# A running-maximum softmax over one gather of the edge rows in three graph-attention layers

## The chip, the cores and the metric

The program runs on one core of a Trainium2 chip, in one launch. The metric is the device time of one execution in microseconds (us). The core's engines each work an instruction list of their own, in order, and meet through semaphores: TensorE (PE), VectorE (DVE), ScalarE (ACT), GpSimd (POOL) and SyncE (SP, which issues DMAs here).

## The reference, cut to what matters

Four blocks follow each other, each with a layer norm ahead of it and a residual sum behind it: three one-head GATv2 layers, a mixture of experts, a two-layer four-head GAT, and a second mixture of experts. Only the first block is touched. There are 1250 nodes of 512 features and 20,000 edges; each node has an edge to itself besides, whose attributes are the mean of those that come in.

```python
for k in range(3):
    xl = x @ Wl[k] + bl[k];  xr = x @ Wr[k] + br[k];  ef = ea2 @ We[k]
    m = leaky_relu(xl[src2] + xr[dst2] + ef, 0.2)
    logit = m @ att[k]
    mx = segment_max(logit, dst2)                 # over the edges of a destination
    ex = exp(logit - mx[dst2])
    alpha = ex / (segment_sum(ex, dst2)[dst2] + 1e-16)
    h = segment_sum(xl[src2] * alpha[:, None], dst2) + b_out[k] + x
    x = relu(layer_norm(h) * gamma[k] + beta[k])
```

## The kernel before, in words

**Tiling.** The nodes lie in NT = 10 tiles of 128. The edges are sorted by destination tile and padded to TILES = 176 tiles of 128 slots; two neighbouring tiles form a super (NSUP = 88), and all edges of a super end in one node tile, whose number is `nidx`. A slot keeps its source row, its destination within the node tile and two attributes. `Oht` holds the transposed one-hot matrix of each tile's destinations. A row of the table `xl_d[k]` in DRAM has 514 columns that count: the 512 of xl, its product with 0.2 att (column 512) and a one (column 513), whose weighted sum is the softmax's denominator.

**A layer**, in the order of the code, each stage a loop of STEPS = 22 steps of UN = 8 tiles:

1. *Own rows.* PE and DVE make the logits of the ten node tiles (`ring_logits`, L1275, L1277).
2. *Logit pass.* POOL gathers a tile's source rows into one of eight places (`gathers`, L639; an index column per tile, two gathers per super). PE forms xr at the edges and the edge term in a PSUM bank: three bf16 products with the one-hot (L980) and one (L982); every fourth tile adds the gathered row by an identity product too (L986). DVE adds the gathered row (L1289; not in every fourth tile), takes the product of relu and att with its row sum in one operation (L1292), and copies column 512 (L1297), which frees the place.
3. *All logits.* Three DVE operations over 186 columns finish them (L1462 on), and `split` cuts them into three bf16 parts.
4. *Maximum pass.* PE transposes 16 tiles' logits (L869), ACT copies them out of PSUM (L745), PE spreads them over a bank masked by the one-hot (L861, L862, L880), and DVE takes the maximum over each super (`maxima`, L1321). Then `node_maxima` and `to_supers` make the maximum of each node and spread it to the supers.
5. *Sum pass.* POOL gathers all rows again into the same eight places, released by PE's sums. Per step PE puts the maxima at the edges (L851), DVE takes logit minus maximum (`exponents`, L1344, L1346, L1349), ACT the exponential (`weights`, L714), DVE the one-hot matrices with the weights in them (`weigh`, L1491, one operation per tile). PE sums the rows of a super in f32 (L1004 for 512 columns, L1005 for two), in two pairs of banks by turns, and DVE adds them to the node tile's rows in `xlx` (L1508), which stand there already multiplied by the own edge's weight (L1484).
6. *End.* DVE divides by the sum, adds the root term and makes the layer norm (L1516 to L1545).

**Order.** Every list is written out by hand. Within an engine an instruction whose semaphore isn't there yet holds all behind it. `do(...)` counts a DVE operation and `settle()` waits until DVE's operations so far have ended; it stands between small operations that depend on each other. On SP's queue the loads of gamma and beta of a layer stand behind `s_wez`, the end of that layer's weight preparation, and the reload of x behind the end of the first layer's sums.

## Time and profile before

| what | value |
|---|---|
| median of 3 runs | 4719.33 us (4717.93 to 4721.15) |
| the profiled execution | 4718.42 us |
| its span, first to last instruction | 4716.6 us |
| mean granted clock of TensorE | 0.888 of full speed |
| PE busy | 3666.9 us (78%), 13956 instructions |
| DVE busy | 2353.0 us (50%), 5618 instructions |
| POOL busy | 1386.3 us (29%), 1519 instructions |
| ACT busy | 638.2 us (14%), 1211 instructions |
| DMA | 499.56 MB, mean 106 GB/s |

Busy time is without waits. PE and the weight loads (PEld) overlap. The granted clock is a share of 2.4 GHz: 0.5 is the lower of its two levels. In a group of instructions, `out<-in xcount | busy, mean ns of one | idle before, releaser` is the busy time, the mean duration and the idle time of the engine ahead of them, with what ended most of it. Timeline rows are start, duration, engine, line, operation, and in brackets the idle time before and what ended it; neighbours of one kind are put together (x2, x3).

### The profile page before, as it was taken

The page shows a single profiled execution, that of the slowest core. Times are in us where ns is not written, and L with a number is a line of the kernel's source. Part 1 is how long each engine was busy: PE and PEld are TensorE (multiplying, and loading weights), DVE is VectorE, ACT ScalarE, POOL GpSimd, SP SyncE. Part 2 cuts the span into 40 slices and gives each one's busy share as a digit, 9 for nine tenths or more (in the row PEclk, how much of TensorE's full clock was granted, in tenths as well). Part 3 has the DMA queues.
Part 4 walks back from the last instruction along what each step waited for, and adds up shares of the span by engine and source line. Part 5 has one row for each costly group of instructions (what it writes and reads, how often), then busy time and mean ns, then how long its engine had stood idle before and what let it go on. Part 6 is the DMA issues. An engine that isn't in the chain of part 4 may idle for free.

```text
span 4716.6 us, 53699 instructions
## 1 busy us (share of the span) xinstructions
PE 3666.9 (78%) x13956; PEld 2034.2 (43%) x14051; DVE 2353.0 (50%) x5618; ACT 638.2 (14%) x1211; POOL 1386.3 (29%) x1519
## 2 busy tenths in 40 slices
PE   6016488897788897788895599999674996598898
PEld 2013233354333354333353477777433652464444
DVE  6036688555688555787556111111247633663233
ACT  0015300000000000000000011111033630462000
POOL 5740077274277274276373200000100000000000
PEclk9569899698899698898797799999887998899799
DMA  2010167176277275276274544455221011101001
GB/s 66 2 30 0 57 186 190 54 207 176 69 197 174 67 208 141 79 199 168 80 208 126 197 177 160 160 187 178 76 103 64 1 42 40 45 1 45 10 27 39
DMA packets 167940, 499.56 MB, mean 106 GB/s; under 512 B 27281, under 2 KB 32120, under 8 KB 167097
## 3 DMA queue, kind: packets, MB, share of 16 engines
q0 software_dynamic: 94560, 293.73, 23.6%
q1 hardware_dynamic: 73161, 201.62, 12.1%
q10 hardware_dynamic: 144, 3.28, 0.2%
q8 instruction: 39, 0.64, 0.1%
q14 instruction: 36, 0.29, 0.0%
HBM read 466.33 MB, written 32.03 MB: 106 GB/s over the span
## 4 chain that ended last, share of the span: by engine, by line
PE 47%; DVE 14%; issue 13%; DMA 11%; POOL 10%; ACT 3%; DVEq 1%; POOLq 0%; SPq 0%; ACTq 0%; PEldq 0%
PE PS L1049 10%; DMA XRT<-xl_d,idxr 9%; POOL XRT L639 5%; PE PS L1059 5%; PE PS L1106 5%; PE PS L1004 5%; POOL slots_d L607 4%; PE PS L1143 3%; PE PS L909 3%; PE PS L1150 3%; DVE RO L1686 2%; PE PS L945 2%; ACT RB L809 2%; PE PS L880 2%; PE PS L861 1%
## 5 line engine op out<-in xcount | busy, mean ns | idle before, releaser
L639 POOL DMA_INDIRECT XRT<-xl_d,idxr x1056 | 1028.9, 974 | 613.4 <-PE PS L1005 277.7
L1004 PE MATMUL PS<-XRT,RW 128*128 128x512 f32 x1056 | 587.6, 645 | 73.6 <-DMA XRT<-xl_d,idxr 49.6
L980 PE MATMUL PS<-XRT,RO 128*128 x1518 | 423.9, 387 | 39.0 <-issue 37.1
L1106 PE MATMUL PS<-RA,RB 128*128 128x257 f32 x1600 | 401.3, 396 | 60.7 <-DVE RB L1711 57.5
L1106 PEld LDWEIGHTS PS<-RA,RB 128*128 128x128 f32 x1600 | 289.1, 192 | 172.7 <-DVE RB L1711 100.7
L1508 DVE TENSOR_TENSOR RA<-RA,PS 128x514 f32 x264 | 182.4, 691 | 333.4 <-PE PS L1005 318.4
L1005 PEld LDWEIGHTS PS<-XRT,RW 128*128 128x128 f32 x1056 | 203.1, 192 | 256.8 <-issue 256.8
L1289 DVE TENSOR_TENSOR RW<-PS,XRT 128x512 f32<-128x512 f32 x396 | 263.1, 687 | 59.7 <-DMA XRT<-xl_d,idxr 37.8
L1637 DVE TENSOR_TENSOR RA<-XRT,PS 128x256 f32<-128x256 f32 x136 | 57.3, 421 | 458.4 <-ACT XRT L762 458.4
L980 PEld LDWEIGHTS PS<-XRT,RO 128*128 x1584 | 155.2, 98 | 302.1 <-issue 188.2
L1292 DVE SCALAR_TENSOR_TENSOR RW<-RW,RB 128x512 f32<-128x512 f32 x396 | 262.1, 686 | 0.0
L1049 PE MATMUL PS<-XRT,RW 128*128 128x256 f32 x1152 | 252.8, 382 | 1.3 <-ACT XRT L756 1.3
L1059 PE MATMUL PS<-XRT,RA 128*128 128x512 f32 x544 | 237.9, 595 | 3.9 <-DVE RA L1637 2.9
L1049 PEld LDWEIGHTS PS<-XRT,RW 128*128 128x128 f32 x1152 | 220.8, 192 | 35.5 <-issue 5.6
L1049 PE MATMUL PS<-XRT,RA 128*128 128x256 f32 x1024 | 222.3, 379 | 0.0
L607 POOL DMA_INDIRECT slots_d<-RO x160 | 191.7, 1198 | 61.0 <-issue 43.7
L1078 PE MATMUL PS<-RW,XRT 128*128 128x512 f32 x480 | 208.0, 593 | 1.6 <-ACT XRT L705 1.6
L909 PE MATMUL PS<-RW,XRT 128*128 128x512 f32 x480 | 209.2, 598 | 0.0
L1049 PEld LDWEIGHTS PS<-XRT,RA 128*128 128x128 f32 x1024 | 194.7, 190 | 29.7 <-issue 3.8
L982 PE MATMUL PS<-RW 128*128 128x512 bf16 x528 | 202.8, 384 | 2.3
L1004 PEld LDWEIGHTS PS<-XRT,RW 128*128 128x128 f32 x1056 | 161.0, 193 | 89.0 <-issue 64.5
L986 PE MATMUL PS<-XRT,cf 128*128 128x512 f32 x264 | 148.2, 643 | 64.9 <-DMA XRT<-xl_d,idxr 63.9
(295 smaller groups left out, 4658.4 us busy)
## 6 DMA issues: line engine op xcount, KB each, us to landing
XRT<-in_L_ffn_w_down SPq DMA_DIRECT2D x17, 2048.0 KB, 9.2
RW<-in_L_ffn_w_gate SPq DMA_DIRECT2D x9, 2048.0 KB, 9.9
RW<-in_L_ffn_w_up SPq DMA_DIRECT2D x9, 2048.0 KB, 14.5
XRT<-xl_d,idxr POOLq DMA_INDIRECT x1056, 3.7
RA<-in_L_ffn_w_gate SPq DMA_DIRECT2D x8, 2048.0 KB, 9.8
RA<-in_L_ffn_w_up SPq DMA_DIRECT2D x8, 2048.0 KB, 14.4
XRT<-m_d SPq DMA_DIRECT2D x16, 640.0 KB, 8.9
y_d<-RB SPq DMA_DIRECT2D x17, 512.0 KB, 9.6
```

The lines of the kernel that those rows point to most:

```text
L607: pool.indirect_dma_start(slots_d, bass.IndirectOffsetOnAxis(ap=sci[0:EP, 8 * h + j:8 * h + j + 1], axis=0), scr[0:EP, 32 * h + 4 * j:32 * ...
L639: pool.indirect_dma_start(ring[:, j, :], None, table, bass.IndirectOffsetOnAxis(ap=index, axis=0)).then_inc(s_g[q], 16)
L909: last = mmul(bank(2 * (n % 2) + side), xT[:, c, n * P:n * P + P], w[:, c, :], start=(c == 0), stop=(c == KC - 1))
L980: mmul(bank(u % 4), Oht[:, bass.ds((i * UN + u) * P, P)], xr3f[:, bass.ds(n * (3 * D) + b * D, D)], start=(b == 0), stop=False)
L1004: mmul(bank(2 * q), wring[:, u, :], ring0[:, u, 0:D], start=(j == 0), stop=(j == 1))
L1005: last = mmul(bank(2 * q + 1, 2), wring[:, u, :], ring0[:, u, D:D + 2], start=(j == 0), stop=(j == 1))
L1049: last = mmul(bank(2 * (b % 2) + side, SUP), wt[:, c, b * P:b * P + P], xgT[:, u, c, :], start=(c == 0), stop=(c == KC - 1))
L1059: last = mmul(bank(4 + j), hidden[:, hb, j * P:j * P + P], wd[u][:, hb, :], start=(hb == 0), stop=(hb == HB0 - 1))
L1078: last = mmul(bank(2 * (n % 2) + side), xTg[:, c, n * P:n * P + P], w[:, c, 512 * side:512 * side + 512], start=(c == 0), stop=(c == kc - 1))
L1106: last = mmul(bank(4 * (g % 2) + j, C + 1), wts[c % 3][:, j * P:j * P + P], hx4[:, s, h, :], start=(s == 0), stop=(s == NT - 1))
L1289: v.tensor_tensor(zr[:, (h + j) % 2, :], bank(j), ring0[:, 4 * h + j, 0:D], ALU.add).then_inc(s_zd, 1)
L1292: v.scalar_tensor_tensor(zr[:, (h + j) % 2, :] if j < 3 else junk, z, 0.0, att, ALU.max, ALU.mult, accum_out=Rt[:, bass.ds(i * UN + 4 * h ...
```

## The change

The three layers' logit pass, maximum pass and sum pass become one pass, `flow`, of steps c = 0 to 94 in the lists of ACT, PE and DVE. Super c's logits are made in step c, its weighted sum in step c + 7 (LAG). Four supers form a batch (BAT). The softmax's maximum is a running one: `Mrun` after a super is the maximum of its node tile's destinations so far, begun anew (`reset`) where a new node tile begins, and the node tile's sums are rescaled by exp(old maximum - new maximum) (`Af`) in the operation that adds a super's sums.

- POOL gathers each row once, into a ring of 24 places (SLOTS = 12 supers) in three regions of SBUF; a place is released by PE's weighted sum twelve supers earlier, and there is a semaphore for each of the twelve. It begins a layer after the weight preparation (`s_wez`) and after its own additions of b_out.
- PE, in step c: `preactivation(c)` as before, but in three banks by turns; then, by c mod 4, `transposed_logits` (0), `masked_logits` (1) or `maxima_at_edges` (2) of the batch before; then `weighted_sum(c - 7)`, four f32 products of 257 columns into banks 5 and 6, which wait for the merge before.
- DVE, in step c: the additions and logits of super c (no copy of column 512); `merge(c - 7)`, one operation that multiplies the node tile's sums by `Af` and adds both banks; then, by c mod 4, `finished_logits` of this batch (3), or `running_maxima` (1) or `exponents` (2) of the batch before. Ahead of the flow `own_logits` finishes the own edges' logits (`Lf`: for a node tile's first super the own logit, which begins its maximum).
- ACT, in step c: by c mod 4 the copy of the transposed logits (0), the exponential of `Af` (2), the exponential of the logits and a negated copy of it (3); then the weighted one-hots of super c - 7, which DVE made before: |iota - destination|, and relu(weight - weight x that), two operations per tile.
- The own rows aren't multiplied by a weight before; the first merge of a node tile does it.
- `split`'s first copy is a multiplication by 1.0. On SP's queue gamma and beta wait for the layer's last weighted sum, and x is loaded again after all three layers.

```diff
-GT = 16
+GT = 8
+BAT = 4
+BATCHES = NSUP // BAT
+SLOTS = 12
+LAG = 7
+LOOPS = (NSUP - SLOTS) // SLOTS
+TAIL = SLOTS * (LOOPS + 1)
+HS = 257
...
+def lin(i, per, c):
+    return c if i is None else i * per + c
+def span(i, per, c, n):
+    return slice(c, c + n) if i is None else bass.ds(i * per + c, n)
...
+ring = ([XRT[:, XW * u:XW * u + XW] for u in range(19)] + [RW[:, 1536 + XW * u:1536 + XW * u + XW] for u in range(3)]
+        + [RB[:, XW * u:XW * u + XW] for u in range(2)])
...
-        sp.wait_ge(s_wez, k + 1)
+        sp.wait_ge(s_pb, NSUP * (k + 1))
         for to, of in ((gamma, "L0_gnn_gamma"), (beta, "L0_gnn_beta")):
...
+    def gathers(k, table):
...
+        def supers(i, first, count):
+            for c in range(first, first + count):
+                b, at = c // BAT, c // BAT % 3
+                if c % BAT == 0:
+                    pool.wait_ge(s_idx, lin(i, SLOTS // BAT, BATCHES * k + b + 1))
+                if i is not None or c >= SLOTS:
+                    pool.wait_ge(s_pb, lin(i, SLOTS, NSUP * k + c - SLOTS + 1))
+                pool.sem_inc(s_pass, 1)
...
+                for j in range(2):
+                    u = 2 * c + j
+                    index = idxr[:, UN * at + u % UN:UN * at + u % UN + 1]
+                    pool.indirect_dma_start(ring[u % (2 * SLOTS)], None, table,
+                                            bass.IndirectOffsetOnAxis(ap=index, axis=0)).then_inc(s_g[c % SLOTS], 16)
+        indices(None, 0, 0)
+        supers(None, 0, SLOTS)
+        with pool.Fori(0, LOOPS) as i:
+            supers(i, SLOTS, SLOTS)
+        supers(None, TAIL, NSUP - TAIL)
...
+    # ACT
+    def flow(k):
+        def step(i, c):
+            b = c // BAT
+            per, at = SLOTS // BAT, BATCHES * k + b
+            if c % BAT == 0 and c >= BAT and b <= BATCHES:
+                act.wait_ge(s_lt, lin(i, per, at))
+                act.copy(lpT[0:3 * GT, :], bank(7, P)[0:3 * GT, :]).then_inc(s_ltc, 1)
+            if c % BAT == 2 and c >= BAT and b <= BATCHES:
+                act.wait_ge(s_as, lin(i, per, at))
+                act.sem_inc(s_apass, 1)
+                act.activation(Af[:, span(i, SLOTS, BAT * (b - 1), BAT)], Af[:, span(i, SLOTS, BAT * (b - 1), BAT)],
+                               ACT.Exp).then_inc(s_ax, 1)
+            if c % BAT == 3 and c >= BAT and b <= BATCHES:
+                w, neg = Wt[:, span(i, 2 * SLOTS, UN * (b - 1), UN)], Wn[:, span(i, 2 * SLOTS, UN * (b - 1), UN)]
+                act.wait_ge(s_we, lin(i, per, at))
+                act.sem_inc(s_apass, 1)
+                act.activation(w, w, ACT.Exp).then_inc(s_ex, 1)
+                act.wait_ge(s_ex, lin(i, 2 * per, 2 * at - 1))
+                act.sem_inc(s_apass, 1)
+                act.activation(neg, w, ACT.Copy, scale=-1.0).then_inc(s_ex, 1)
+                act.wait_ge(s_ex, lin(i, 2 * per, 2 * at))
+            if c >= LAG:
+                sup = c - LAG
+                if NSUP * k + sup >= 2:
+                    act.wait_ge(s_pb, lin(i, SLOTS, NSUP * k + sup - 1))
+                act.sem_inc(s_apass, 1)
+                for j in range(2):
+                    t = 2 * sup + j
+                    act.activation(wring[:, t % 4, :], iota, ACT.Abs, scale=-1.0,
+                                   bias=slots[:, span(i, 2 * SLOTS, t, 1), 1:2].rearrange("p t c -> p (t c)")).then_inc(s_ab, 1)
+                for j in range(2):
+                    t = 2 * sup + j
+                    act.wait_ge(s_ab, lin(i, 2 * SLOTS, TILES * k + t + 1))
+                    act.sem_inc(s_apass, 1)
+                    last = act.activation(wring[:, t % 4, :], wring[:, t % 4, :], ACT.Relu,
+                                          scale=Wn[:, span(i, 2 * SLOTS, t, 1)], bias=Wt[:, span(i, 2 * SLOTS, t, 1)])
+                last.then_inc(s_wb, 1)
...
+    # PE
+    def flow(k):
...
+        def transposed_logits(i, b):
+            pe.wait_ge(s_lp, lin(i, SLOTS // BAT, BATCHES * k + b + 1))
+            mmul(bank(7, P)[0:3 * GT, :], lp, identb, start=True, stop=True).then_inc(s_lt, 1)
+        def masked_logits(i, b):
+            for m in range(2):
...
+                    pe.wait_ge(s_ltc, lin(i, SLOTS // BAT, BATCHES * k + b + 1))
                 for j in range(4):
...
                 last.then_inc(s_mx, 1)
+        def maxima_at_edges(i, b):
+            pe.wait_ge(s_md, lin(i, SLOTS // BAT, BATCHES * k + b + 1))
+            for j in range(UN):
+                last = mmul(bank(7)[:, 256 + 3 * j:259 + 3 * j], onehots(i, UN * b + j, 1), mp[:, 3 * (j // 2):3 * (j // 2) + 3],
+                            start=True, stop=True)
+            last.then_inc(s_ae, 1)
+        def weighted_sum(i, c):
+            pe.wait_ge(s_wb, lin(i, SLOTS, NSUP * k + c + 1))
+            if NSUP * k + c:
+                pe.wait_ge(s_ac, lin(i, SLOTS, NSUP * k + c))
+            for j in range(2):
+                t = 2 * c + j
+                for half in range(2):
+                    last = mmul(bank(5 + half, HS), wring[:, t % 4, :], ring[t % (2 * SLOTS)][:, HS * half:HS * half + HS],
+                                start=(j == 0), stop=(j == 1))
+            last.then_inc(s_pb, 1)
+        def step(i, c):
+            if c < NSUP:
+                preactivation(i, c)
+            b = c // BAT - 1
+            if 0 <= b < BATCHES:
+                if c % BAT == 0:
+                    transposed_logits(i, b)
+                if c % BAT == 1:
+                    masked_logits(i, b)
+                if c % BAT == 2:
+                    maxima_at_edges(i, b)
+            if c >= LAG:
+                weighted_sum(i, c - LAG)
...
+    # DVE
+        do(v.tensor_scalar(dst3[0], src, 1.0, None, ALU.mult))
...
+    def own_logits():
+        own = Rt[:, TILES:COLS]
+        do(v.tensor_scalar(Eat, slots[:, :, 2], sm[:, 92:93], None, ALU.mult))
+        settle()
...
+        do(v.tensor_tensor(tmp880, own.unsqueeze(2).to_broadcast([P, NT, NSUP]), gneg[:, :, :], ALU.add))
+        settle()
+        do(v.tensor_reduce(Lf, tmp880.rearrange("p n s -> p s n"), AX.X, ALU.max))
+        settle()
+        do(v.tensor_tensor(Lf, Lf, later, ALU.add))
+        do(v.memset(Mrun[:, 0:1], -BIG))
+        settle()
...
+    def flow(k):
+        def logits(i, c):
...
+            if c % 2 == 0:
+                add(1)
                 for j in range(2):
+                    dve.wait_ge(s_zd, lin(i, apt, added + j + 1))
+                    logit(j, zr[:, j ^ (c // 2 % 2), :])
+            else:
+                dve.wait_ge(s_z, lin(i, 2 * SLOTS, done + 2))
+                logit(1, bank((2 * c + 1) % 3))
+                dve.wait_ge(s_zd, lin(i, apt, added + 1))
+                logit(0, zr[:, c // 2 % 2, :])
+        def finished_logits(i, b):
+            at = span(i, 2 * SLOTS, UN * b, UN)
+            dve.wait_ge(s_st, lin(i, 2 * SLOTS, COLS * k + NT + UN * (b + 1)))
...
+                do(v.scalar_tensor_tensor(r, r, 1.0 - SLOPE, al, ALU.mult, ALU.add))
+            settle()
+            do(v.tensor_tensor(Rt[:, at], Rt[:, at], Eat[:, at], ALU.add))
+            settle()
+            split([lp[:, GT * p:GT * p + GT] for p in range(3)], Rt[:, at], lrest)
+            v.tensor_copy(sm[:, 0:1], sm[:, 1:2]).then_inc(s_lp, 1)
+        def running_maxima(i, b):
+            at, at1 = span(i, SLOTS, BAT * b, BAT), span(i, SLOTS, BAT * b + 1, BAT)
+            for m in range(2):
+                dve.wait_ge(s_mx, lin(i, 2 * SLOTS // BAT, 2 * (BATCHES * k + b) + m + 1))
+                do(v.tensor_reduce(Ms[:, span(i, SLOTS, BAT * b + 2 * m, 2)], bank(3 + m).rearrange("p (s t) -> p s t", s=2), AX.X, ALU.max))
+            settle()
+            do(v.tensor_tensor(Ms[:, at], Ms[:, at], Lf[:, at], ALU.max))
+            settle()
+            do(v.tensor_tensor_scan(Mrun[:, at1], reset[:, at], Ms[:, at], Mrun[:, span(i, SLOTS, BAT * b, 1)], ALU.add, ALU.max))
+            settle()
+            mps = mp.rearrange("p (s b) -> p s b", b=3)
+            split([mps[:, :, p] for p in range(3)], Mrun[:, at1], mrest)
+            v.tensor_copy(sm[:, 0:1], sm[:, 1:2]).then_inc(s_md, 1)
+            do(v.tensor_tensor(pv, Mrun[:, at], reset[:, at], ALU.add))
+            settle()
+            do(v.tensor_tensor(pv, pv, Lf[:, at], ALU.max))
+            settle()
+            v.tensor_tensor(Af[:, at], pv, Mrun[:, at1], ALU.subtract).then_inc(s_as, 1)
+        def exponents(i, b):
+            at = span(i, 2 * SLOTS, UN * b, UN)
+            dve.wait_ge(s_ae, lin(i, SLOTS // BAT, BATCHES * k + b + 1))
+            do(v.tensor_reduce(Wt[:, at], PS[:, 7 * 512 + 256:7 * 512 + 256 + 3 * UN].rearrange("p (t b) -> p t b", b=3), AX.X, ALU.add))
+            settle()
+            do(v.tensor_tensor(Wt[:, at], Rt[:, at], Wt[:, at], ALU.subtract))
+            settle()
+            v.tensor_scalar(Wt[:, at], Wt[:, at], 0.0, None, ALU.min).then_inc(s_we, 1)
+        def merge(i, c):
+            n = dve.value_load(nidx[0:1, span(i, SLOTS, c, 1)], min_val=0, max_val=NT - 1)
+            sums = RA[:, bass.ds(n * XW, D + 2)].rearrange("p (h c) -> p h c", h=2)
+            if c % BAT == 0:
+                dve.wait_ge(s_ax, lin(i, SLOTS // BAT, BATCHES * k + c // BAT + 1))
+            dve.wait_ge(s_pb, lin(i, SLOTS, NSUP * k + c + 1))
+            if NSUP * k + c:
+                dve.wait_ge(s_ac, lin(i, SLOTS, NSUP * k + c))
+            v.scalar_tensor_tensor(sums, sums, Af[:, span(i, SLOTS, c, 1)],
+                                   PS[:, 5 * 512:7 * 512].rearrange("p (h c) -> p h c", h=2)[:, :, 0:HS],
+                                   ALU.mult, ALU.add).then_inc(s_ac, 1)
+        def step(i, c):
+            if c < NSUP:
+                logits(i, c)
+            if c >= LAG:
+                merge(i, c - LAG)
+            if c % BAT == BAT - 1 and c < NSUP:
+                finished_logits(i, c // BAT)
+            b = c // BAT - 1
+            if 0 <= b < BATCHES:
+                if c % BAT == 1:
+                    running_maxima(i, b)
+                if c % BAT == 2:
+                    exponents(i, b)
...
+        own_rows(k)
+        own_logits()
+        flow(k)

```

(Indentation is cut by eight columns. `s_we`, `s_as`, `s_lp`, `s_md`, `s_mx` and `s_ac` are DVE's and PE's signals to each other and to ACT: weights' exponents, rescale factors' exponents, finished logits, maxima, masked logits, merges. All three lists run twelve steps written out, six times twelve in a loop, and the rest written out.)

## Rows read from the trace of the kernel before

**Rows 1.** The chain that ended last, by line, shares of the whole span.
```profile
PE PS L1049 10%; DMA XRT<-xl_d,idxr 9%; POOL XRT L639 5%; PE PS L1059 5%; PE PS L1106 5%; PE PS L1004 5%; POOL slots_d L607 4%; PE PS L1143 3%; PE PS L909 3%; PE PS L1150 3%; DVE RO L1686 2%; PE PS L945 2%; ACT RB L809 2%; PE PS L880 2%; PE PS L861 1%
```

**Rows 2.** Stretches: length, busy of PE, PEld, DVE, ACT, POOL, clock, DMA share, GB/s.
```profile
588.00:826.00 238.00, 206.59 (x769) 82.57 (x791) 201.81 (x568) 0.00 (x0) 174.69 (x189) 0.98 0.71 187
826.00:906.00 80.00, 69.66 (x276) 22.34 (x277) 39.54 (x63) 4.13 (x12) 8.01 (x10) 0.52 0.10 27
911.00:1141.00 230.00, 206.02 (x860) 115.95 (x860) 117.32 (x334) 5.66 (x22) 164.76 (x189) 0.98 0.73 193
2700.00:2720.00 20.00, 20.00 (x94) 17.62 (x94) 2.19 (x6) 2.04 (x6) 0.00 (x0) 1.00 0.26 88
```

**Rows 3.** The page's groups: the gathers of all three layers.
```profile
L639 POOL DMA_INDIRECT XRT<-xl_d,idxr x1056 | 1028.9, 974 | 613.4 <-PE PS L1005 277.7
```

**Rows 4.** Timeline of POOL in the first sum pass: one gather.
```profile
1126.85 0.94 POOL L639 DMA_INDIRECT XRT<-xl_d,idxr  x1 [0.30 <-issue]
```

**Rows 5.** Timeline of DVE: layer 0's last own row, last sum and norm.
```profile
587.52 0.69 DVE L1277 SCALAR_TENSOR_TENSOR RW<-RW,RB 128x512 f32<-128x512 f32 x1
...
1143.63 0.69 DVE L1508 TENSOR_TENSOR RA<-RA,PS 128x514 f32 x1 [2.42 <-PE PS L1005]
...
1159.14 1.42 DVE L1533 SCALAR_TENSOR_TENSOR RA<-RA,mv,RB 128x512 f32<-128x512 f32 x2
```

**Rows 6.** Timeline of PE: two tiles of the logit pass; masks of the maximum pass.
```profile
680.37 0.82 PE L980 MATMUL PS<-XRT,RO 128*128 x3
...
681.25 0.81 PE L980 MATMUL PS<-XRT,RO 128*128 x3
...
843.06 0.61 PE L861 MATMUL PS<-RO,cb 128*128 x1
...
844.57 0.30 PE L869 MATMUL PS<-cb,RW 128*48 128x128 bf16 x1
```

**Rows 7.** Timeline of DVE: logit pass, then a step's exponents in the sum pass.
```profile
680.12 1.28 DVE L1289 TENSOR_TENSOR RW<-PS,XRT 128x512 f32<-128x512 f32 x2
681.31 0.68 DVE L1292 SCALAR_TENSOR_TENSOR RW<-RW,RB 128x512 f32<-128x512 f32 x1
...
681.92 0.69 DVE L1292 SCALAR_TENSOR_TENSOR RW<-RW,RB 128x512 f32<-128x512 f32 x1
...
1009.32 0.18 DVE L1344 TENSOR_REDUCE RW<-PS 128x24 f32 x1
1009.65 0.17 DVE L1346 TENSOR_TENSOR RW<-RW  x1
1009.85 0.18 DVE L1349 TENSOR_SCALAR RW<-RW  x1
```

**Rows 8.** Groups of DVE by form: the maxima.
```profile
L1321 DVE TENSOR_REDUCE Mx<-PS 128x512 f32 x132 | 91.3, 691 | 118.3 <-PE PS L880 118.3
```

**Rows 9.** Groups of ACT by form.
```profile
L806 ACT ACTIVATE RO<-XRT,al 128x384 f32<-128x384 f32 x104 | 62.4, 600 | 0.0
L806 ACT ACTIVATE RO<-XRT,al 128x512 f32<-128x512 f32 x56 | 39.6, 708 | 14.9 <-DMA XRT<-m_d 14.6
...
L714 ACT ACTIVATE RW<-RW x66 | 13.8, 209 | 625.7 <-DVE RW L1349 625.7
L734 ACT COPY RW<-PS 128x128 bf16 x44 | 12.0, 272 | 0.0
...
L711 ACT ACT_TABLE_LOAD x3 | 3.8, 1283 | 0.1
```

**Rows 10.** Timeline of PE in the logit pass: a wait for a gather.
```profile
769.38 1.13 PE L986 MATMUL PS<-XRT,cf 128*128 128x512 f32 x2 [1.77 <-DMA XRT<-xl_d,idxr]
```

**Rows 11.** Two stretches of the logit pass, around that wait.
```profile
765.00:770.00 5.00, 3.23 (x14) 1.27 (x12) 3.64 (x11) 0.00 (x0) 3.78 (x5) 1.00 0.74 187
770.00:775.00 5.00, 4.66 (x14) 1.69 (x13) 3.05 (x9) 0.00 (x0) 3.92 (x6) 0.66 0.77 220
```

**Rows 12.** DMA issues: KB each, median us from issue to landing.
```profile
XRT<-x_d SPq DMA_DIRECT2D x1, 2560.0 KB, 8.7
```

More of the change, by code:

```diff
@@ L47 @@
 CHUNKS1 = H * len(PASSES) * NT
[L48 to L51 removed]
+assert TILES % UN == 0 and KC == 4 and NSUP % BAT == 0 and BAT * 2 == GT and SLOTS % BAT == 0
 IDENT, IOTA, TRI, ONES = 0, P, 2 * P, 3 * P
@@ L230, in build @@
         wsel = RW[:, 1792:2048].bitcast(BF16)
-        bl, br, att = (RB[:, 512 * k:512 * k + 512] for k in range(3))
+        bl, br, bout, att = (RB[:, 512 * k:512 * k + 512] for k in range(4))
         we0, we1 = bl, br
         gamma, beta = bl, br
-        bout = RB[:, 1536:2048]
         xrf, junk, small = bank(4), bank(5), bank(7)
         xr3f = RT[:, 5120:12800].bitcast(BF16)
-        Mx = sb("Mx", [P, H, NSUP])
+        first = sb("first", [P, 4, NSUP])
+        reset, later, Ms = first[:, 0, :], first[:, 1, :], first[:, 2, :]
         Lal = sb("Lal", [P, COLS])
+        Eat = Lal[:, 0:COLS]
         esp = sb("esp", [P, 12, 32], BF16)
@@ L364, in build @@
         s_pass = sem("s_pass")
-        s_g = [sem(f"s_g{q}") for q in range(4)]
-        s_slotA = sem("s_slotA")
+        s_g = [sem(f"s_g{q}") for q in range(SLOTS)]
         s_apass = sem("s_apass")
@@ L706, in keep_wide @@
                                    bank(banks[g % 2]).rearrange("p (c t) -> p c t", c=4), func).then_inc(s_tpc, 1)
-            def weights(nth, w):
-                act.wait_ge(s_we, (STEPS + 1) * nth + 1)
-                act.activation(w[:, TILES:COLS, :], w[:, TILES:COLS, :], ACT.Exp).then_inc(s_ex, 1)
-                with act.Fori(0, STEPS) as i:
-                    act.wait_ge(s_we, i + (STEPS + 1) * nth + 2)
-                    act.activation(w[:, bass.ds(i * UN, UN), :], w[:, bass.ds(i * UN, UN), :], ACT.Exp).then_inc(s_ex, 1)
+            def flow(k):
[35 more added lines that the diff above has]
+                        last.then_inc(s_wb, 1)
+                for c in range(SLOTS):
+                    step(None, c)
+                with act.Fori(0, LOOPS) as i:
+                    for c in range(SLOTS, 2 * SLOTS):
+                        step(i, c)
+                for c in range(TAIL, NSUP + LAG):
+                    step(None, c)
@@ L892, in _ @@
+                for c in range(SLOTS):
+                    step(None, c)
+                with pe.Fori(0, LOOPS) as i:
+                    for c in range(SLOTS, 2 * SLOTS):
+                        step(i, c)
+                for c in range(TAIL, NSUP + LAG):
+                    step(None, c)
             pe.wait_ge(s_const, 32)
@@ L1009, in _ @@
-                with pe.Fori(0, STEPS - 1) as i:
-                    sums(i, True)
-                sums(STEPS - 1, False)
+                flow(k)
             transposed(3 * NT, 1, 3, hin_block)
@@ L1340, in exponents @@
-            def exponents(i, nth, to, logits, w):
-                at = bass.ds(i * UN, UN)
-                dve.wait_ge(s_md, i + STEPS * nth + 1)
-                do(v.tensor_reduce(w[:, at, :], at_edge(to, w.shape[2]), AX.X, ALU.add))
-                settle()
-                do(v.tensor_tensor(w[:, at, :], logits[:, at, :], w[:, at, :], ALU.subtract))
-                settle()
-                v.tensor_scalar(w[:, at, :], w[:, at, :], 0.0, None, ALU.min).then_inc(s_we, 1)
-            def node_maxima(tmp, parts, whole, own, heads):
-                for hd in range(heads):
-                    do(v.tensor_tensor(tmp, Mx[:, hd, :].unsqueeze(1).to_broadcast([P, NT, NSUP]), gneg[:, :, :], ALU.add))
+                    split([lp[:, GT * p:GT * p + GT] for p in range(3)], Rt[:, at], lrest)
@@ L1362, in _ @@
+                for c in range(SLOTS):
+                    step(None, c)
+                with dve.Fori(0, LOOPS) as i, S.loop(i, LOOPS, STEPS_IN_BODY):
+                    for c in range(SLOTS, 2 * SLOTS):
+                        step(i, c)
+                for c in range(TAIL, NSUP + LAG):
+                    step(None, c)
             for k in range(3):
@@ L1465, in _ @@
-                settle()
-                v.scalar_tensor_tensor(Rt, slots[:, :, 3], sm[:, 93:94], Rt, ALU.mult, ALU.add).then_inc(s_L, 1)
-                dve.wait_ge(s_L, k + 1)
-                group = lambda r: r.rearrange("p (g j) -> p g j", j=GT)
-                of = lp0.rearrange("p (g b j) -> p g b j", b=3, j=GT)
-                split([of[:, :, b, :] for b in range(3)], group(Rt[:, 0:TILES]), group(lrest0))
-                v.tensor_copy(sm[:, 0:1], sm[:, 1:2]).then_inc(s_lp, 1)
-                with dve.Fori(0, STEPS // 2) as i:
-                    for u in range(2):
-                        maxima(i * 2 + u, HALVES * k, 1, 2 * u, 2)
```

317 lines of the change are left out of this document (96 added, 221 removed).

## The prediction

> **What bounds the kernel now.** I read the page's chain first, then its slices, then the stretches of the first layer, then lines and the timeline of one step in each. By line the chain has the layers' gathers with 9% as transfers and 5% as POOL's issues, the sums' products (L1004) with 5%, and the maximum pass's (L861, L880) with 3% [rows 1]: a fifth of the span and more hangs on the three layers. In layer 0 three stretches follow each other: the logit pass (238 us), the maximum pass (80 us) and the sum pass (230 us) [rows 2]. In the first and the third POOL issues 176 gathers each (1056 in all [rows 3]) at about 1.25 us (0.95 us plus 0.3 us between two [rows 4]), so 10 us per step of eight; PE is 87 to 90% busy beside it. From the end of the own rows to the last sum layer 0 takes 1144.3 - 588.2 = 556 us [rows 5]; the pattern occurs three times, within 4 us, 557 us on the mean. All of this is replaced.
>
> **The change, part by part.** *Removed:* the maximum pass, the second 176 gathers of a layer, and the 80 us in which the clock stood at 0.52. POOL is no bound after it: 176 x 1.25 = 220 us per layer, asked for twelve supers ahead.
>
> *Moved:* each super (256 edge slots, two tiles) now passes through logits, batch work for four supers and, seven supers later, its weighted sum. By work alone a round of four supers costs:
> - PE: eight tiles at 0.88 (681.25 - 680.37), two f32 products of 512 columns at 0.85, sixteen f32 products of 257 at 0.43 (94 passes of 256 columns in 20 us, two per product), masks about 2.2. Sum 17.8 us [rows 2, 6].
> - DVE: per super one and a half additions and two logits, 2.25 (0.64 and 0.61 each where they follow each other [rows 7]), 0.69 per rescaled sum [rows 5], two reductions at 0.69 [rows 8], 21 small operations. A small one starts 0.33 or 0.20 us after the one before it [rows 7]; I take 0.25. Sum 18.4 us.
> - ACT: four weight operations per super, some 7 us in all.
>
> *Added waits decide, because every engine works its list in order.* ACT's step first waits for the batch's product of that step (the transposed logits in step 0 of four, the rescale factors in step 2, the exponents in step 3) and only then makes the weights of super c-7, although those depend on older data in two of three cases. PE sums c-7 last in its step; DVE merges c-7 *before* it starts the batch work of the step. So the batch work of one step is followed by ACT, PE's sum and the merge before the next batch work starts. One round, in order:
> 1. After the merge of step 1: two reductions 1.4, ten small operations to the rescale argument 2.5. 3.9.
> 2. ACT: exponential 0.21, four weight operations 1.45 with a wake-up 0.1; PE: 0.1, four products 1.72, 0.3 until DVE starts. 3.9.
> 3. Merge 0.69, three small operations 0.75. 1.45.
> 4. ACT: exponential, negated copy and wake-ups 0.75, weights 1.45; PE 2.1. 4.3.
> 5. Merge 0.69, finished logits, eight small 2.0. 2.7.
> 6. PE transposes 0.4; ACT copies 0.27, makes weights 1.45, wakes 0.1; PE sums 1.8. 4.0.
> 7. PE goes on with the next super's two tiles and the direct product 2.6, the masks 1.6 (1.51 per four tiles at the lower clock, about 0.8 at the upper [rows 6]), and the sum that DVE waits for 2.0. 6.2.
> 8. Merge 0.7.
>
> Sum 27.2 us per round. DVE's logits and PE's other tiles lie beside steps 2, 4 and 6. The weights are two operations with a pointer and two with two pointers on 128 columns; before there are none. From below: 0.27 each (a 128-column copy); from above 0.39, worked out from 0.60 at 384 columns less two of the steps to 512 (0.107) [rows 9]. I take 1.45 for four, nearer the upper row, which has a pointer too, and subtract its overlap; bounds 1.1 and 1.7. With small operations at 0.20 to 0.33 as well, a round at the full clock lies between 25.1 and 29.7 us.
>
> *The clock.* At 769.4 PE had waited 1.77 us for a gather [rows 10]; the stretch behind it was granted 0.66 after 1.00, so two thirds of those 5 us went at 1.2 GHz [rows 11]. In each round PE stands still longer: about 4 us in step 2 (for the maxima, then, after 0.4 us of work, for the weights) and about 2 us in steps 3 and 0. One such fall takes 1.7 us of PE's work, two take 3.4; without any it is 0, and if all is at 1.2 GHz PE's part of the chain (four sums, the tiles and masks of step 7: 11.2 us) doubles. I take 2.5, between one and two falls. A round is 29.7 us.
> The Trainium skill ("TensorE: Matmul & The Clock Gate", section "HAM oscillation — how this bites in real kernels") says that an engine that waits between its groups of matmuls goes back to half rate each time and starts the next group slow. The rows agree that it happens; by the rule in full it is the third rival below.
>
> *Beside the rounds:* before the flow DVE computes own logits per super: two operations of 880 columns and six small ones, about 5 us; below 2 if only small ones counted, above 8. Filling and draining add 8 us to 22 rounds (four supers of logits before the first batch 13, seven supers behind the last 41, less the round of 30 that these replace and 16 for the first sums, which don't exist yet). Layer: 22 x 29.7 + 8 + 5 = 666 us against 557, so +109, and +327 in three.
>
> *Costed at nothing:* the later gamma and beta and, in the third layer, x behind them on SP's queue. They are issued after the last sum and are needed 15 us later (1159.1 against 1143.6 + 0.7 [rows 5]); a load of x's size lands in 8.7 us after about 2 us of issues [rows 12]. Without that cover it is at most 10 us once, and it can't help. POOL waits for the end of the weight preparation and for its own ten additions; DVE spends 13 us on own rows and 5 on own logits after that, which hides the first gathers; otherwise 4 us per layer. The copy turned into a multiplication is 0.69 from PSUM either way.
>
> Span 4716.6, execution 4718.4 against a median of 4719.3: 4718.4 + 327 = 5045 us.
>
> **The rivals.**
> - *Overlap as the lag of seven suggests (faster).* If the engines run ahead of each other, the busiest one sets the time: 22 x 18.4 + 30 + 5 = 440 us per layer, -117, so 4367. For it: PE is already at 90% in the sum pass with one step of lead. Against it: ACT's waits stand ahead of its weights, the sums have one accumulator (two banks) and the merge stands ahead of the batch work. The sign turns at (557 - 13)/22 = 24.7 us per round, a little below my lower bound at the full clock: part of the steps must overlap for the loss to end.
> - *Rounds in series, but the clock stays up.* For it: in the logit pass PE is at work 207 of 238 us and the stretch was granted 0.98 [rows 2]. Then 22 x 27.2 + 13 = 611, +54 per layer: 4881.
> - *Rounds in series with the clock down almost throughout.* For it: the maximum pass, 0.52 with PE almost always at work. Against it: in step 7 PE works for over 5 us without a stop, and where it never stops, in 2700 to 2720, the clock stands at 1.00 [rows 2]. 22 x 38.4 + 13 = 858, +301: 5621.
> - *Table loads.* One takes 1.28 us [rows 9]. If the exponential and the weights' functions change tables, four loads per round lie on the chain, 5.1 us, +113 per layer: 5384. The Trainium skill ("ScalarE: Activation LUTs", section "Table sets: the hidden batching unit") says that abs and relu stand in every set; by that there is none. No run here shows abs.
>
> **How the numbers follow.** Forecast 5045 with chance 0.55, its own range 4930 to 5190 (falls 1.7 to 3.4 and half of the bounds of the small costs: rounds of 27.9 to 31.8). Clock up 0.21, overlap 0.14, clock down 0.05, table loads 0.02, others 0.03. The 80% range is 4770 to 5330: rounds of 25.5 (clock up, small costs near their lower bounds) to 34 (half of PE's chain at the lower clock, small costs above). It leaves out overlap, clock down and table loads. Faster and slower count from 0.2%, 9 us, about what a measurement here can tell from none. Faster: overlap and a little of the others, 0.17; same 0.03; slower 0.80.
>
> **What would show it.** Right: DVE's idle time ended by PE's weighted sums in every super, some 1.5 us each; PE's idle time ended by ACT's weights and DVE's maxima; ACT's weights starting right behind its batch operation; four supers in 27 to 31 us; a granted clock of 0.8 to 0.9 in the flow; 528 gathers with POOL mostly waiting for sums. Wrong: supers at 4.6 us with PE or DVE over 95% busy (overlap); a clock of 0.98 (the second rival) or near 0.5 (the third); loads of tables in the flow; small operations at 0.4 us, which would put a round above 30 at the full clock; idle time ended by gathers.

## The result and the profile after

| | before | after |
|---|---|---|
| median of 4 runs | 4718.63 us | 5099.59 us (5094.74 to 5101.85) |
| span of the profiled execution | 4716.6 us | 5092.8 us |
| own rows to last sum, layers 0, 1, 2 | 556.1, 559.9, 555.3 us | 684.3, 685.9, 682.1 us |

The ratio is 1.081 [1.079, 1.082]: slower, as forecast, by 381 us where 327 were forecast. The three layers hold all of it: 3 x (684.1 - 557.1) = 381.

The chain by line, for [rows 1]: the gathers are gone from it, and the weighted sums (L954) and ACT's weights (L760) stand in it.
```profile
PE PS L1093 9%; PE PS L954 5%; PE PS L1103 5%; PE PS L1150 5%; PE PS L1187 3%; PE PS L1194 3%; DVE RO L1736 2%; ACT RB L862 1%; PE PS L1160 1%; DVE RB L1761 1%; DVE RO L1723 1%; DVE RO L1755 1%; ACT RW L760 1%; PE PS L916 1%; DVE first L1406 1%
```
The gathers, for [rows 3] (the part of the ring in XRT): POOL's waits for sums (740 us) are nearly twice its work (403).
```profile
L651 POOL DMA_INDIRECT XRT<-xl_d,idxr x423 | 402.9, 953 | 852.4 <-PE PS L954 740.1
```
The stretch of each layer, columns as in [rows 2]. PE has 498 busy us in layer 0 and DVE 367, as much as before to 13 and 4 us (485.63 and 363.48 in 588 to 1144); POOL fell from 347 to 161, and ACT rose from 10 to 151, since the weighted one-hots are its work now. No engine has more than three quarters of the stretch: what the stretch gained, 128 us, is waiting on PE and DVE, part of it for ACT's new work.
```profile
588.00:1272.00 684.00, 498.33 (x1958) 287.04 (x1958) 367.40 (x1078) 150.77 (x442) 160.59 (x185) 0.85 0.24 65
1409.00:2095.00 686.00, 497.32 (x1958) 286.68 (x1958) 367.48 (x1080) 151.10 (x442) 161.12 (x185) 0.86 0.25 65
2232.00:2914.00 682.00, 493.59 (x1958) 284.90 (x1957) 367.33 (x1079) 151.10 (x442) 160.62 (x185) 0.86 0.24 65
```
The waits in layer 0 (engine, line waited, what for: us in total, times, longest) name the ring that was forecast: DVE's merge (L1440) waits for PE's sum, PE's sum for ACT's weights (L760), ACT for DVE's maxima and exponents (L1419, L1429) and for PE's transposed logits (L925), and PE for DVE's maxima (L1414).
```profile
ACT RW L736 <- DVE RW L1419: 272.9, 21, 13.3
...
DVE RA L1440 <- PE PS L954: 226.9, 83, 6.3
ACT RW L732 <- PE PS L925: 144.6, 22, 42.3
...
ACT RW L742 <- DVE RW L1429: 113.4, 22, 5.6
PE PS L954 <- ACT RW L760: 109.9, 64, 3.7
PE PS L943 <- DVE sm L1414: 50.1, 22, 3.6
```
One round of the timeline, from the merge of step 1 of four to the next one, 30.61 us later:
```profile
849.37 0.75 DVE L1440 SCALAR_TENSOR_TENSOR RA<-RA,RW,PS 128x514 f32 x1 [1.93 <-PE PS L954]
...
853.26 1.04 PE L943 MATMUL PS<-RW,RO 128*128 128x3 bf16 x8 [2.36 <-DVE sm L1414]
...
853.55 0.17 DVE L1419 TENSOR_TENSOR RW<-RW 128x4 f32 x1
...
853.92 0.21 ACT L736 ACTIVATE RW<-RW  x1 [13.11 <-DVE RW L1419]
...
855.77 3.34 PE L954 MATMUL PS<-XRT,RW 128*128 128x257 f32 x8 [1.46 <-ACT RW L760]
...
859.30 0.75 DVE L1440 SCALAR_TENSOR_TENSOR RA<-RA,RW,PS 128x514 f32 x1 [3.06 <-PE PS L954]
...
860.87 0.21 ACT L742 ACTIVATE RW<-RW  x1 [5.16 <-DVE RW L1429]
...
863.31 2.00 PE L954 MATMUL PS<-XRT,RW 128*128 128x257 f32 x8 [1.27 <-ACT RW L760]
...
865.48 0.75 DVE L1440 SCALAR_TENSOR_TENSOR RA<-RA,RW,PS 128x514 f32 x1 [1.97 <-PE PS L954]
...
867.90 0.23 PE L925 MATMUL PS<-cb,RW 128*24 128x128 bf16 x1 [0.86 <-DVE sm L1399]
...
870.01 2.08 PE L954 MATMUL PS<-XRT,RW 128*128 128x257 f32 x4 [1.88 <-ACT RW L760]
...
871.88 1.76 PE L954 MATMUL PS<-RW 128*128 128x257 f32 x4
...
873.84 0.75 DVE L1440 SCALAR_TENSOR_TENSOR RA<-RA,RW,PS 128x514 f32 x1 [3.46 <-PE PS L954]
...
877.77 2.00 PE L954 MATMUL PS<-RW 128*128 128x257 f32 x8
...
879.98 0.75 DVE L1440 SCALAR_TENSOR_TENSOR RA<-RA,RW,PS 128x514 f32 x1 [2.29 <-PE PS L954]
```
Every DVE merge waits for PE, every sum but the last for ACT, and the sum of one super takes 3.3 and 3.6 us in steps 2 and 0 and 2.0 in the others (of two rows of one sum, from the start of the first to the end of the second). The stretches of the round by its merges show why, in the granted clock (the last column but two):
```profile
849.40:854.00 4.60, 2.24 (x14) 1.07 (x12) 3.81 (x14) 0.08 (x1) 1.89 (x2) 1.00 0.41 104
854.00:859.30 5.30, 3.84 (x12) 2.65 (x12) 2.25 (x6) 1.65 (x5) 0.00 (x0) 0.71 0.02 9
859.30:865.50 6.20, 4.93 (x20) 2.75 (x19) 3.21 (x10) 1.88 (x6) 2.11 (x3) 0.97 0.33 85
865.50:873.80 8.30, 5.57 (x19) 3.44 (x17) 4.54 (x14) 3.18 (x9) 1.89 (x2) 0.79 0.23 64
873.80:880.00 6.20, 6.20 (x32) 3.35 (x30) 2.73 (x7) 0.00 (x0) 1.89 (x2) 1.00 0.31 87
```

### The profile page after: what moved, and what is told of

It is laid out like the page before. It is cut to its first block, busy times and chain, and to the rows that moved or that the text cites. A ratio compares the mean times of both kernels' runs of the same rounds, so it can differ in the third digit from the quotient of the medians.

```text
span 5092.8 us, 53761 instructions
## 1 busy us (share of the span) xinstructions
PE 3701.2 (73%) x14083; PEld 2222.1 (44%) x14084; DVE 2360.6 (46%) x5931; ACT 1060.5 (21%) x2429; POOL 831.5 (16%) x919
## 4 chain that ended last, share of the span: by engine, by line
PE 34%; DVE 10%; issue 6%; ACT 3%; DMA 1%; POOL 1%; ACTq 0%; DVEq 0%; POOLq 0%; SPq 0%; PEldq 0%
PE PS L1093 9%; PE PS L954 5%; PE PS L1103 5%; PE PS L1150 5%; PE PS L1187 3%; PE PS L1194 3%; DVE RO L1736 2%; ACT RB L862 1%; PE PS L1160 1%; DVE RB L1761 1%; DVE RO L1723 1%; DVE RO L1755 1%; ACT RW L760 1%; PE PS L916 1%; DVE first L1406 1%
## 5 line engine op out<-in xcount | busy, mean ns | idle before, releaser
L954 PE MATMUL PS<-XRT,RW 128*128 128x257 f32 x1692 | 578.6, 499 | 298.0 <-ACT RW L760 288.5
L954 PEld LDWEIGHTS PS<-XRT,RW 128*128 128x128 f32 x1692 | 395.8, 246 | 441.3 <-ACT RW L760 316.9
L651 POOL DMA_INDIRECT XRT<-xl_d,idxr x423 | 402.9, 953 | 852.4 <-PE PS L954 740.1
L1440 DVE SCALAR_TENSOR_TENSOR RA<-RA,RW,PS 128x514 f32 x264 | 198.1, 751 | 694.7 <-PE PS L954 677.9
L916 PE MATMUL PS<-XRT,RO 128*128 x1584 | 457.9, 400 | 16.4 <-DVE RW L1325 7.5
L916 PEld LDWEIGHTS PS<-XRT,RO 128*128 (+1 forms) x1584 | 166.2, 105 | 218.3 <-issue 68.2
L1361 DVE TENSOR_TENSOR RW<-PS,XRT 128x512 f32<-128x512 f32 x333 | 219.7, 688 | 59.0 <-issue 53.2
L1093 PEld LDWEIGHTS PS<-XRT,RW 128*128 128x128 f32 x1152 | 220.8, 192 | 35.6 <-issue 5.6
L760 ACT ACTIVATE RW<-RW 128x128 f32<-128x128 f32 x528 | 230.3, 483 | 0.1
L754 ACT ACTIVATE RW<-cf,slots 128x128 f32<-128x128 f32 x528 | 182.0, 391 | 37.9 <-ACT RW L745 17.1
```

Source lines behind the costliest of these rows:

```text
L651: pool.indirect_dma_start(ring[u % (2 * SLOTS)], None, table, bass.IndirectOffsetOnAxis(ap=index, axis=0)).then_inc(s_g[c % SLOTS], 16)
L760: last = act.activation(wring[:, t % 4, :], wring[:, t % 4, :], ACT.Relu, scale=Wn[:, span(i, 2 * SLOTS, t, 1)], bias=Wt[:, span(i, 2 * SL ...
L916: mmul(b, onehots(i, t, 1), xr3f[:, bass.ds(n * (3 * D) + part * D, D)], start=(part == 0), stop=False)
L954: last = mmul(bank(5 + half, HS), wring[:, t % 4, :], ring[t % (2 * SLOTS)][:, HS * half:HS * half + HS], start=(j == 0), stop=(j == 1))
L1093: last = mmul(bank(2 * (b % 2) + side, SUP), wt[:, c, b * P:b * P + P], xgT[:, u, c, :], start=(c == 0), stop=(c == KC - 1))
L1361: v.tensor_tensor(zr[:, j ^ (c // 2 % 2), :], bank((2 * c + j) % 3), ring[u][:, 0:D], ALU.add).then_inc(s_zd, 1)
```

## The experiments

A *round* is four supers, read from the starts of DVE's merges (18 rounds in the middle of layer 0). The clock is that of 650 to 950 us, inside layer 0's flow of each run. All ratios are to the kernel before.

| run | median us | ratio, 95% interval | round us | clock |
|---|---|---|---|---|
| changed kernel | 5099.6 | 1.081 [1.079, 1.082] | 30.7 | 0.86 |
| e1 weights first in two steps | 4737.3 | 1.004 [1.003, 1.006] | 25.1 | 0.94 |
| e2 lag 8 alone | 5116.1 | 1.084 [1.082, 1.086] | 30.9 | 0.85 |
| e3 fillers | 4921.2 | 1.043 [1.042, 1.045] | 27.8 | 0.99 |
| e4 weights and sums first | 4633.9 | 0.982 [0.981, 0.984] | 23.8 | 0.93 |
| e5 the same, lag 8 | 4390.7 | 0.931 [0.929, 0.932] | 19.6 | 0.99 |
| e6 weights first, lag 8 | 4633.5 | 0.982 [0.980, 0.984] | 23.4 | 0.94 |
| e7 e5 written out | 4278.6 | 0.906 [0.905, 0.908] | 17.8 | 1.00 |
| e8 changed, written out | 4970.1 | 1.053 [1.050, 1.056] | 28.3 | 0.87 |
| e9 e5, DVE written out | 4300.8 | 0.911 [0.909, 0.912] | 18.0 | 1.00 |
| e10 before, written out | 4726.9 | 1.001 [1.000, 1.002] | | |
| e11 e8 with fillers | 4832.9 | 1.023 [1.021, 1.025] | 26.2 | 1.00 |

**e1: ACT's order, in two steps of four.** `batch` and `onehots_of` are the two halves of ACT's step.
```diff
+                    parts = (onehots_of, batch) if c % BAT in (0, 2) else (batch, onehots_of)
+                    for part in parts:
+                        part()
```


> The changed kernel, but in steps 0 and 2 of four ACT makes the weighted one-hots of super c-7 before it waits for the batch's product of that step (they depend on nothing of it). Theory (rounds of four supers in series, ACT's weights of steps 0 and 2 on the chain): PE's sum in these two steps starts right behind the transposed logits or the maxima, so the two steps lose 0.3 + 1.5 us each, and as much again where DVE's logits now cover the sum and the clock doesn't fall; a round of 24 to 27 us after 30.7, so 4640 to 4860 us, likeliest 4700. Rival (one engine's work sets the pace, the order of ACT's list is covered by the lag): no change, 5090 to 5110.

362 us less, in the band, with the order of eight activations per round changed and no work taken away. On the mean, steps 2 and 0 fell from 10.2 to 7.6 and from 8.4 to 5.9 us and step 1 from 6.1 to 5.4, while step 3 stayed at 6.1. Part of this is the clock, which rose to 0.94; e3 holds the clock up by itself. The round of 25.1 us against the forecast's break-even of 24.7 gives 4737 against 4715, so that point stood where it was put.
```profile
650.00:950.00 300.00, 240.46 (x1064) 136.74 (x1062) 194.06 (x577) 82.06 (x240) 93.89 (x108) 0.94 0.32 85
```

**e2: the lag alone.**
```diff
-LAG = 7
+LAG = 8
```


> The changed kernel with LAG = 8 for 7 and nothing else: one super more between logits and weighted sum. Theory (the order of the lists within a step makes the chain, not the age of the data): rounds stay at 30.7 us, one more step to drain, 3 to 8 us per layer, so 5105 to 5125 us. Rival (the lag is too short for the weights to be ready): step 3 of four no longer depends on the exponents just made and the engines overlap, rounds of 25 us or less, under 4750 us.

As the theory has it: 16 us slower. The age of the data wasn't what the sums waited for.

**e3: the clock alone.** `keep(i, c, n)` waits for the merge before and issues n products into bank 5.
```diff
+                        mmul(bank(5, P), ident, ident, start=True, stop=True)
...
+                            keep(i, c, 8 * busy)
                             maxima_at_edges(i, b)
...
+                    keep(i, c, (7, 0, 5, 4)[c % BAT] * busy)
                     if c >= LAG:
                         weighted_sum(i, c - LAG)
```


> The changed kernel with small f32 products of 128 columns (0.2 us each at the full clock) that PE makes ahead of its waits, into the accumulator's bank before the sum begins it: 8 before the maxima's wait and 5 before the weights in step 2 of four, 4 before the weights in step 3, 2 and 7 in step 0. Their results are overwritten. Theory (3.5 us of each round are two falls of the clock that follow PE's waits): the granted clock in the flow goes from 0.86 to over 0.95, the sums of steps 2 and 0 from 3.4 to 1.8 us, rounds from 30.7 to some 27.5, so about 4890 us (4860 to 4960). Rival (the clock is beside the chain): the products only take time, 5100 to 5200.

178 us less with *more* work. The rows of 650 to 950, first of the changed kernel, then of this one: the clock goes from 0.86 to 0.99, and a round from 30.7 to 27.8 us, so holding the clock up is worth about 3.0 us per round, the time of the products themselves already paid. If the clock were worth as much in e1, 2.7 of its 5.7 us would be left for the order itself.
```profile
650.00:950.00 300.00, 218.63 (x867) 127.22 (x866) 161.96 (x479) 66.06 (x194) 75.69 (x87) 0.86 0.26 69
```
```profile
650.00:950.00 300.00, 273.12 (x1527) 187.47 (x1527) 178.80 (x525) 74.22 (x219) 84.76 (x97) 0.99 0.29 77
```

**e4: PE's order too.**
```diff
+                    if c >= LAG:
+                        weighted_sum(i, c - LAG)
                     b = c // BAT - 1
...
-                    if c >= LAG:
-                        weighted_sum(i, c - LAG)
```


> As the run with the weights first in steps 0 and 2, and PE makes the weighted sum of super c-7 before the batch's product of the step, not behind it. Theory: DVE's merge waits for the batch's work in step 3 alone (the exponents just made), some 2 us, and DVE's maxima for PE's masks some 1.5 us; a round of 20.5 to 23.5 us, near DVE's 18.4 of work, so 4430 to 4620 us, faster than the kernel before. Rival (something else than this order holds the rounds): over 4640.

Faster than the kernel before by 1.8%, but 14 us over the band. Step 3 is what was mis-sized: 6.8 us, since DVE waits 4.60 us there, not 2. ACT needs the exponents, and PE's own wait for them (2.33 us) takes the clock down once more:
```profile
806.23 3.57 PE L962 MATMUL PS<-XRT,RW 128*128 128x257 f32 x8 [2.33 <-ACT RW L764]
...
809.95 0.75 DVE L1448 SCALAR_TENSOR_TENSOR RA<-RA,RW,PS 128x514 f32 x1 [4.60 <-PE PS L962]
```

**e5 and e6: the lag again, where the order lets it count, and PE's order left as it was.** e5 is e4 with ACT's weights first in all four steps and LAG = 8; e6 is e5 without PE's edit.

> ACT makes the weighted one-hots ahead of the batch's operation in every step, PE the weighted sums ahead of the batch's product, and LAG = 8, so that no sum needs exponents of its own step. Theory: what was left of the series with LAG = 7 (DVE's 4.6 us wait in step 3 of four, behind exponents, weights and a sum at the lower clock) goes; rounds of 19 to 21 us near DVE's 18.4 of work, so 22 x 20 + 15 = 455 us per layer for the 557 of the kernel before: 4410 us (4330 to 4480). By the run with LAG = 8 alone the lag was worth nothing (+16 us); here it is worth over 150 us against the run with weights and sums first, if the order was what kept the lag from counting. Rival (PE's f32 sums or the clock set the pace): over 4550.

> LAG = 8 and ACT's weights first in every step, PE's order as in the changed kernel (sums behind the batch's products). Theory: the weights leave the chain, PE's sum behind the maxima and behind the transposed logits is covered by DVE's own logits, and step 1 keeps its 6.15 us (tiles, masks and sum in a row); intervals of some 5.7, 6.15, 6.3 and 3.8 us, a round of 22: 4530 us (4480 to 4620). Rival (PE's order is what matters, not ACT's): as the run with the weights first in two steps, 4700 or more.

The edit of the lag that cost 16 us alone is, together with ACT's order in step 3, worth 243 us here (4633.9 to 4390.7). These two can't be parted: with a lag of 7 the weights of step 3 need the exponents of that very step. The overlap that the lag makes possible is there once no list holds it back. e6 lies 14 us over its band at 23.4 us a round: PE still stands still for the maxima (2.3 us a round), and the clock falls behind it. So the order of both engines counts: ACT's in two steps was worth 362 us alone, PE's 103 us on top of it (e1 to e4) and 243 us with the longer lag (e6 to e5). PE's order alone was not run. The first two rows, both of e5, show the clock back at 0.99 and one stop of DVE with nothing to wait for, at the edge of its loop. The third is the sum of these stops over layer 0 (us in total, times, longest):
```profile
650.00:950.00 300.00, 276.64 (x1320) 166.29 (x1343) 247.78 (x737) 102.58 (x301) 118.26 (x136) 0.99 0.40 107
...
816.22 1.29 DVE L1369 TENSOR_TENSOR RW<-PS,XRT 128x512 f32<-128x512 f32 x2 [3.64 <-issue]
...
DVE RW L1369 <- issue: 17.8, 6, 3.6
```

**e7, e8 and e9: no loop.** In e7 and e8 on ACT, PE and DVE, in e9 on DVE alone:
```diff
-                for c in range(SLOTS):
-                    step(None, c)
-                with dve.Fori(0, LOOPS) as i, S.loop(i, LOOPS, STEPS_IN_BODY):
-                    for c in range(SLOTS, 2 * SLOTS):
-                        step(i, c)
-                for c in range(TAIL, NSUP + LAG):
+                for c in range(NSUP + LAG):
                     step(None, c)
```


> The fastest version so far (weights and sums first, LAG = 8), with the steps of ACT, PE and DVE written out 95 times, no loop of twelve steps. In the run before, DVE stood still 3 us on the mean, six times a layer, with nothing to wait for, at the loop's entry and back edges (17.8 us a layer), and step 3 of four took 5.9 us on the mean where 4.7 is its least. Theory (the jump is what costs): 18 to 25 us less per layer, so 4330 us (4310 to 4345). Rival (the list has to be fetched either way): 4380 to 4400.

> The changed kernel with the steps of ACT, PE and DVE written out, no loop. DVE's stops at the loop's edges add up to 17.9 us a layer here too. Theory (rounds in series: they lie beside ACT's weights and PE's sums in part, since step 0 of four is 8.3 us on the mean and 8.0 at its least): 0 to 8 us less per layer, 5075 to 5100 us. Rival (they are on the chain): 5040 to 5050.

> Weights and sums first, LAG = 8, and DVE's steps alone written out; ACT and PE keep their loop of twelve steps. Theory (it is DVE's stop at the loop's edges, 3 us six times a layer, and its small operations, 0.20 to 0.39 us in the loop and 0.20 written out): nearly all of the 112 us that writing out all three brought, 4280 to 4310 us. Rival (PE's and ACT's own edges count as much): 4320 to 4380.

Both e7 and e8 went further than expected, 112 and 130 us, and e8 past its rival too: the loop's cost was not hidden beside other waits, as its theory had it. The stop at the edge is one part; the other is that small operations which depend on each other start 0.20 us apart when written out, and several of them 0.32 to 0.44 apart in the loop (the last section has the rows). e9 says that in e5 it is DVE's loop: 90 of the 112 us. e7 is the fastest kernel, 9.4% under the kernel before, and PE is the bound in it: busy 298 of 300 us at the full clock, and a round of 17.76 us is the 17.8 that the prediction summed for PE's work. The 18.4 that it summed for DVE was too much, since a round now takes less.
```profile
650.00:950.00 300.00, 297.75 (x1470) 182.62 (x1497) 271.14 (x821) 108.41 (x336) 135.94 (x153) 1.00 0.45 120
```

**e10: the control.** The same for the loops of the three passes of the kernel before.
```diff
-                with pool.Fori(0, STEPS // 2) as i:
+                for i in range(STEPS // 2):
```


> The kernel before, with the loops of its three layers (logit, maximum and sum pass, on all engines) written out. Theory (POOL's gathers at 1.25 us set two of the three passes, which a loop on another engine doesn't change; the maximum pass may lose a few us): 4690 to 4720 us, so what the new order gains over it is not the loop's. Rival (a loop costs any kernel some 40 us a layer): 4590 to 4610.

No change, some 7 us above the band's end: writing out the loops gives the old order nothing of what e7 gains. POOL's gathers keep their 0.30 us between two there.

**e11: parting e8.** e8 and e3 together.

> The changed kernel with all steps written out and the small f32 products ahead of PE's waits: the clock held up, to part what writing out saves in operations from what it saves in falls of the clock. Written out alone took 2.4 us off a round (30.7 to 28.3); with the products alone a round was 27.8. If the 2.4 us are shorter work (small operations, wake-ups, the loop's edges), a round here is 25.4, some 4770 us; if they are falls that no longer happen, it stays near 27.8, some 4920; half and half gives 26.6, 4840 us, which is what I expect (4800 to 4880).

4833 us, in the band: a round of 26.2 us, at a clock of 1.00. Against e3's 27.8, writing out saves 1.55 us of work per round; against e8's 28.3, holding the clock up is still worth some 2.1 there, 0.9 less than with the loop. So of the 2.4 us about two thirds are shorter work.

## Why the prediction was right

*What was removed* went as said: 528 gathers, POOL no bound, and no long stretch near 0.5 like the 80 us of the maximum pass: each layer's stretch has 0.85 or 0.86. Of the signs named for "right", DVE's waits for sums came out longer than the 1.5 us each, at 2.7 (226.9 us in 83).

*Rounds in series* are shown: the order of ACT's list, with the work unchanged, moves the time by 362 us (e1), the order of ACT's and PE's with the lag by 709 us (e5). Term by term, in the round above (forecast at the full clock, measured):

| step | forecast | measured |
|---|---|---|
| 1 maxima to the rescale argument | 3.9 | 3.7 |
| 2 exponential, weights, sum | 3.9 | 5.6 |
| 3 merge, exponents | 1.45 | 1.4 |
| 4 exponential, copy, weights, sum | 4.3 | 4.8 |
| 5 merge, finished logits | 2.7 | 2.4 |
| 6 transpose, weights, sum | 4.0 | 6.0 |
| 7 tiles, masks, sum | 6.2 | 6.1 |
| 8 merge | 0.7 | 0.7 |
| sum | 27.2 | 30.6 |

More than all of the excess stands in steps 2, 4 and 6, the ones with a sum behind a wait: 4.2 us, where the forecast allowed 2.5 for the clock. In the stretches of steps 2 and 6 the clock was at 0.71 and 0.79. Step 4 was 0.5 us over at 0.97, so not all of it is the clock. With the clock held up (e3) the round was 27.8, against the second rival's 27.2.

*The clock* is the term that was mis-sized: 2.5 us taken "between one and two falls", about 3.0 measured by e3 (3.5 against the sum at the full clock). Two falls per round, 3.4 us, was the right end: PE's waits ahead of the sums in steps 2 and 6 (2.36 + 1.46, 0.86 + 1.88 us) came ahead of a fall of the clock each, the 1.27 in step 4 hardly (0.97). Over a layer, 22 x (30.74 - 29.7) = 23 us, less 5 for filling and ends (684.1 - 22 x 30.74 = 8, where 13 were taken), make the 18 us, three times 54, by which the forecast fell short. It came this near with some luck: steps 1, 3, 5 and 7 took 0.65 us less per round than forecast, 14 us a layer, which with the 5 us hid half of what steps 2, 4 and 6 took too much.

*The weights* take 0.39 and 0.48 us per operation, four of them 1.5 us up to PE's start, inside the bounds. Both rows are of layer 0:
```profile
L760 ACT ACTIVATE RW<-RW 128x128 f32<-128x128 f32 x176 | 76.7, 483 | 0.0
L754 ACT ACTIVATE RW<-cf,slots 128x128 f32<-128x128 f32 x176 | 60.6, 392 | 11.9 <-ACT RW L745 5.4 <-PE PS L954 4.2
```
*Small and hidden costs:* own logits took 4.7 us (587.73 to 592.42; 5 forecast). The loads moved on SP's queue cost nothing: the time from one layer's last sum to the next layer's own rows is 137.3 and 136.6 us after 137.8 and 137.3, and from the third layer's last sum to the end 2179 us after 2182.

*The rivals.* Overlap was not what this kernel does, but what it can: e5 came to 4391, and the rival's 4367 stood for just that, though with PE and not DVE as the bound once the loop was gone (e7). The first condition named against it, ACT's waits ahead of its weights, was half of it (e1: 362 of 709 us). The clock down throughout did not occur (0.86). Table loads: one per layer, none in the rounds.
```profile
L736 ACT ACT_TABLE_LOAD x3 | 3.8, 1283 | 27.7 <-DVE RW L1419 27.7
```

*Not tried:* PE's order alone, a second accumulator for the sums (all eight banks are taken), and batches of eight.

## What to carry to other kernels

A lag between pipeline stages is worth nothing while an engine's list puts a wait for young data ahead of work on old data: in each list, put the work on the oldest data first, then add the lag (16 us lost alone; 243 gained behind the order, with the last step's order that the lag allowed). Sum a serial round engine by engine through the lists, then ask what each wait does to PE's clock. Where a loop with a long body or small dependent operations lies on the chain, try writing it out: 112 us here (e7), but nothing in the kernel before, where the gathers set the pace (e10).
